# Expert gate and up products as three F32R products of split weights and rows

### What does this kernel compute?

```python
xn = layernorm(x)
x = x + banded_attention(xn) + ffn0(xn)
xn = layernorm(x)
x = x + full_attention(xn) + ffn1(xn)

# ffn0: router softmax, the best two experts, their weights normalised
output = output + combine[:, e] * ((silu(flat @ Wg[e]) * (flat @ Wu[e])) @ Wd[e])   # 128 -> 512 -> 128
# ffn1: router softmax, the best expert, capacity 640
expert_out = relu(dispatched @ w1 + b1) @ w2 + b2                                   # 128 -> 512 -> 128
```

### Which lines change?

Gate, up and the layer 1 up weights are split into a high part in F32R and the rest, and so is each transposed tile (high on ScalarE, rest on VectorE). Each fp32 product of `experts` becomes three F32R products. In layer 0 GpSimd splits the weights in 16 pieces during the banded attention, the pieces go to `gu_parts` in DRAM, and the parts (8 MB) are loaded after the last row scatter: the high parts into their own buffer, the rest over `xnT` and `xn_all`. The down weights, loaded there before, are now loaded at the start of the expert stage. In layer 1 the second layer norm splits the up weights with its `split` option; their parts are loaded during the last attention batch, and the down weights alone at the start of the stage. Also, `combine` works in 4 chunks in place of 8, and in the banded attention VectorE's `invert` comes ahead of `normalise`.

```diff
@@ banded_attention, sync @@
+            def store_parts(piece, done):
+                sp.wait_ge(gu_low, ONE + done)
+                alone(sp)
+                for part, half in ((0, gu_hi), (1, gu_lo)):
+                    sp.dma_start(gu_parts[piece, :, part, :].rearrange("a p n -> p (a n)"), half.bitcast(F32)).then_inc(gu_stored, 16)
             with sp.Fori(0, B) as b:
                 for g in range(G):
                     weights = qkv_parts[g]
+                    piece = b * G + g
+                    if g:
+                        store_parts(bass.ds(piece - 1, 1), piece)
+                    alone(sp)
+                    sp.dma_start(gu_raw, gu[:, bass.ds(piece, 1), :].rearrange("p a n -> p (a n)")).then_inc(gu_loaded, 16)
...
+                store_parts(bass.ds(b * G + G - 1, 1), b * G + G)
+            sp.wait_ge(gu_stored, ONE + 2 * 16 * B * G)
+            sp.wait_ge(scatter.sent, B * G * scatter.each)
             sp.wait_ge(xn_lo_ready, ONE + 2 * B)
             for dst, src in ahead:
                 sp.dma_start(dst, src).then_inc(ahead_loaded, 16)
@@ banded_attention, gpsimd @@
                     if u % 8:
                         scatter.step(pool, b * G + u // 8)
+                    else:
+                        piece = b * G + u // 8
+                        pool.wait_ge(gu_loaded, ONE + (piece + 1) * 16)
+                        pool.wait_ge(gu_stored, ONE + piece * 32)
+                        alone(pool)
+                        nc.gpsimd.tensor_copy(gu_hi, gu_raw).then_inc(gu_high, 1)
+                        pool.wait_ge(gu_high, ONE + piece + 1)
+                        nc.gpsimd.tensor_tensor(gu_lo, gu_raw, gu_hi.bitcast(F32), ALU.subtract).then_inc(gu_low, 1)
@@ banded_attention, vector @@
-                    for stage, m in ((normalise, s - 3), (invert, s - 2), (mask_scores, s), (add_out, s - 4), (keep_turned, s - 1)):
+                    for stage, m in ((invert, s - 2), (normalise, s - 3), (mask_scores, s), (add_out, s - 4), (keep_turned, s - 1)):
@@ combine @@
-    NC = NT // 4
+    NC = 4
@@ experts @@
+            for dst, src in early:
+                sp.dma_start(dst, src).then_inc(loaded, 16)
+            if early:
+                sp.wait_ge(loaded, ONE + 16 * len(early))
             for dst, src in loads:
                 sp.dma_start(dst, src).then_inc(loaded, 16)
...
-            if loads:
-                pe.wait_ge(loaded, ONE + 16 * len(loads))
-            if ahead:
-                ahead_loaded, loads_ahead = ahead
-                pe.wait_ge(ahead_loaded, 16 * loads_ahead)
+            if early:
+                pe.wait_ge(loaded, ONE + 16 * len(early))
+            ahead_loaded, loads_ahead = ahead
+            pe.wait_ge(ahead_loaded, 16 * loads_ahead)
...
-                    ins = nc.tensor.matmul(ps[:, 1 + 2 * j, :], xT[:, 1 - j, :], row(w_gate, up_of), start=True, stop=True)
-                    if swiglu:
-                        ins = nc.tensor.matmul(ps[:, 2 + 2 * j, :], xT[:, 1 - j, :], row(w_up, up_of), start=True, stop=True)
+                    for bank, w in ((1 + 2 * j, w_gate), (2 + 2 * j, w_up)) if swiglu else ((1 + 2 * j, w_gate),):
+                        for k, (part, of) in enumerate(((0, 0), (0, 1), (1, 0))):
+                            ins = nc.tensor.matmul(ps[:, bank, :], xT[:, 1 - j, part, :], row(w[of], up_of), start=k == 0, stop=k == 2)
...
+                    if at == 0:
+                        pe.wait_ge(loaded, ONE + 16 * (len(early) + len(loads)))
...
-                    nc.scalar.copy(xT[:, j, :], ps[:, 0, 0:P]).then_inc(xT_ready, 1)
+                    nc.scalar.copy(xT[:, j, 0, :], ps[:, 0, 0:P]).then_inc(xT_parts, 1)
...
+                    dve.wait_ge(xT_parts, ONE + 2 * s + 1)
+                    nc.vector.tensor_tensor(xT[:, j, 1, :], ps[:, 0, 0:P], xT[:, j, 0, :].bitcast(F32), ALU.subtract).then_inc(xT_parts, 1)
@@ full_attention @@
+        @block.sync
+        def _(sp):
+            sp.wait_ge(xnb_ready, ONE + B)
+            sp.wait_ge(scatter.sent, B * scatter.each)
+            for dst, src in ahead:
+                sp.dma_start(dst, src).then_inc(ahead_loaded, 16)
@@ build @@
-        ahead = pairs(weights0) + [(t["down0"], src["down0"])]
+        ahead = [(gu_hi[:].bitcast(F32), high(gu_parts)), (xnT_rows, low(gu_parts[0:E])), (xn_rows, low(gu_parts[E:]))]
...
-                t["ident"], sb, ps, sem, alone, ahead=(ahead_loaded, len(ahead)))
+                t["ident"], sb, ps, sem, alone, pairs(["down0"]), (), (ahead_loaded[0], len(ahead)))
...
-                   zero=rows_in[1:] + rows_out[1:], plan=plans[0], rows=by_token(rows_out[0], 2))
+                   zero=rows_in[1:] + rows_out[1:], plan=plans[0], rows=by_token(rows_out[0], 2),
+                   split=(src["up1"].rearrange("p e f -> p (e f)").rearrange("p (g n) -> p g n", g=G), up_parts))
...
-                t["ident"], sb, ps, sem, alone, pairs(["up1", "bup1", "down1", "bdown1"]))
+                t["ident"], sb, ps, sem, alone, pairs(["down1"]), pairs(["bup1", "bdown1"]), (ahead_loaded[1], len(ahead)))
```

More of the change, by code:

```diff
@@ L88, in layer_norm @@
     first_loaded, rest_loaded, zero_ready = sem(name + "first_loaded"), sem(name + "rest_loaded"), sem(name + "zero_ready")
-    added, measured, var_ready, rooted = sem(name + "added"), sem(name + "measured"), sem(name + "var_ready"), sem(name + "rooted")
+    added = sem(name + "added") if plan else None
+    measured, var_ready, rooted = sem(name + "measured"), sem(name + "var_ready"), sem(name + "rooted")
     aggregated, rstd_ready, xn_ready = sem(name + "aggregated"), sem(name + "rstd_ready"), sem(name + "xn_ready")
@@ L92, in layer_norm @@
     ps_l = ps[:, 2, 0:NT * E].rearrange("p (t e) -> p t e", e=E)
-    bias_out, skip_ready = sem(name + "bias_out"), sem(name + "skip_ready")
+    if values_out:
+        bias_out, skip_ready = sem(name + "bias_out"), sem(name + "skip_ready")
     if split:
@@ L97, in layer_norm @@
         w_src, w_parts = split
-        w_raw, w_hi, w_lo = sb(name + "w_raw", [P, G, QKV]), sb(name + "w_hi", [P, G, QKV], F32R), sb(name + "w_lo", [P, G, QKV], F32R)
+        w_shape = [P, G, w_src.shape[2]]
+        w_raw, w_hi, w_lo = sb(name + "w_raw", w_shape), sb(name + "w_hi", w_shape, F32R), sb(name + "w_lo", w_shape, F32R)
     def tiles(i, n=1):
@@ L228, in layer_norm, with banded_attention @@
     return rest_loaded, 16 * (len(rest) + len(zero) + (2 * G if split else 0))
-def banded_attention(nc, x, xnT, qkv_parts, ahead, ahead_loaded, wo, biases, cos, sin, mask, ident, scatter, sb, ps, sem, alone):
+def banded_attention(nc, x, xnT, qkv_parts, gu, gu_stage, gu_parts, ahead, ahead_loaded, wo, biases, cos, sin, mask, ident, scatter, sb, ps, sem, alone):
     sem, start = count_from_one(nc, sem)
@@ L260, in banded_attention @@
     ctx_summed, scale_ready, ctxT_ready = sem("a0_ctx_summed"), sem("a0_scale_ready"), sem("a0_ctxT_ready")
+    gu_loaded, gu_high, gu_low, gu_stored = sem("a0_gu_loaded"), sem("a0_gu_high"), sem("a0_gu_low"), sem("a0_gu_stored")
+    gu_raw, gu_hi, gu_lo = gu_stage[:, 0, :].bitcast(F32), gu_stage[:, 1, :], gu_stage[:, 2, :]
     out_ready, out_added, recip_done = sem("a0_out_ready"), sem("a0_out_added"), sem("a0_recip_done")
@@ L745, in __init__ @@
         self.nc, self.xn_all, self.plan, self.rows, self.last, self.tiles, self.alone, self.top = nc, xn_all, plan, rows, last, tiles, alone, top
+        self.each = 16 * tiles * top
         self.xn, self.index, self.slots = sb(name + "xn", [P, top, tiles, RW]), sb(name + "index", [P, top, tiles], U32), slots
@@ L777, in tiles @@
     def tiles(c):
-        return slice(4 * c, 4 * c + 4)
+        return slice(c * (NT // NC), (c + 1) * (NT // NC))
     with nc.Block() as block:
@@ L797, in experts @@
 def experts(nc, name, steps, rows_in, rows_out, last, expert, w_gate, w_up, w_down, b_up, b_down, ones, ident, sb, ps, sem, alone,
-            loads=(), ahead=None):
+            loads, early, ahead):
     zero_sem = sem
     sem, start = count_from_one(nc, sem)
-    xt, xT = sb(name + "xt", [P, UNROLL, RW]), sb(name + "xT", [P, 2, P])
+    xt, xT = sb(name + "xt", [P, UNROLL, RW]), sb(name + "xT", [P, 2, 2, P], F32R)
     tags, tag = sb(name + "tags", [P, UNROLL, 2], U32), sb(name + "tag", [P, 2, 2], U32)
@@ L811, in experts @@
     tagged, tag_ready = sem(name + "tagged"), sem(name + "tag_ready")
-    x_turned, xT_ready = sem(name + "x_turned"), sem(name + "xT_ready")
-    up_ready, act_ready, h_ready = sem(name + "up_ready"), sem(name + "act_ready"), sem(name + "h_ready")
+    x_turned, xT_parts = sem(name + "x_turned"), sem(name + "xT_parts")
+    up_ready, h_ready = sem(name + "up_ready"), sem(name + "h_ready")
+    act_ready = sem(name + "act_ready") if w_up is not None else up_ready
     h_turned, hT_ready, y_ready = sem(name + "h_turned"), sem(name + "hT_ready"), sem(name + "y_ready")
@@ L863, in _ @@
                     pe.wait_ge(x_loaded[at], ONE + (i + 1) * 16)
```

(52 more changed lines are left out.)

### What does the profiler show before the change?

How to read it: one execution, slowest core, us unless ns; L and a number is a source line. 1 busy time by engine, 2 the same in 40 slices (tenths; PEclk the granted TensorE clock), 3 DMA queues, 4 the chain that set the end, 5 groups by cost and what they waited for, 6 DMA issues and landing times. The chain is left out here.

```text
span 2272.2 us, 47120 instructions
## 1 busy us (share of the span) xinstructions
PE 1981.4 (87%) x14064; PEld 1264.8 (56%) x14065; DVE 1480.7 (65%) x3375; ACT 1266.8 (56%) x3071; POOL 668.9 (29%) x661
## 2 busy tenths in 40 slices
PE   4399999999999989999436999999999999997794
PEld 4288788788888876666322433433343334332573
DVE  5577767777767763333547887877877787871343
ACT  1166666665666654444101676766777677776342
POOL 2254435444454422333125113122212311300232
PEclk6699999999999999999656899999999999999897
DMA  9110011101011301111520000000000000000213
GB/s 278 47 57 31 30 31 48 38 30 31 30 48 38 140 12 34 40 41 40 149 53 10 1 1 1 1 12 1 1 1 12 1 1 1 11 1 17 90 39 93
DMA packets 73125, 87.54 MB, mean 39 GB/s; under 512 B 8847, under 2 KB 60952, under 8 KB 72146
## 3 DMA queue, kind: packets, MB, share of 16 engines
q1 hardware_dynamic: 65938, 72.05, 10.9%
q0 software_dynamic: 6976, 12.84, 1.7%
HBM read 54.61 MB, written 31.68 MB: 38 GB/s over the span
## 5 line engine op out<-in xcount | busy, mean ns | idle before, releaser
L1422 ACT ACTIVATE a_probT<-ps 128x512 f32<-128x512 f32 x1024 | 544.9, 600 | 257.2 <-PE ps L1256 256.2
L1316 DVE TENSOR_REDUCE a_halfmax<-ps 128x2 f32<-128x1024 f32 x512 | 601.4, 1220 | 119.8 <-PE ps L1203 116.2
L1256 PE MATMUL ps<-a_qm,a_padded 64*128 64x512 f32 x1024 | 363.2, 446 | 9.2 <-ACT a_probT L1422 6.8
L1256 PEld LDWEIGHTS ps<-a_qm,a_padded 64*128 64x128 f32 x1024 | 161.5, 187 | 304.8 <-ACT a_probT L1422 271.3
L561 ACT ACTIVATE a_prob<-a_masked,a_negmax 128x256 f32<-128x256 f32 (+1 forms) x512 | 249.4, 489 | 141.2 <-DVE a_negmax L495 139.2
L1203 PE MATMUL ps<-a_padded,a_qs 64*128 64x512 f32 x1024 | 285.7, 477 | 46.0 <-DVE a_halfmax L1316 23.8
L1266 PE MATMUL ps<-a_probT,a_vaug 128*32 128x512 f32 x2048 | 275.4, 610 | 0.7 <-ACT a_probT L1422 0.7
L338 POOL TENSOR_TENSOR a_qk<-a_rope 128x512 f32<-128x512 f32 x128 | 163.0, 1286 | 293.3 <-DVE a_rope L478 285.2
L1143 POOL TENSOR_SCALAR a_padded<-a_ks,strip 128x512 fp32r<-128x512 f32 x64 | 99.4, 1565 | 495.4 <-ACT a_ks L1377 495.4
L382 PE MATMUL ps<-a_xn_hi,a_w_qk 128*128 128x512 f32 x512 | 199.5, 432 | 31.3 <-DMA a_w_qk<-qkv_parts 20.6
L844 POOL DMA_INDIRECT rows_out<-e_y,e_tag x120 | 116.8, 973 | 285.1 <-DMA rows_out<-e_y,e_tag 153.3
(11 more groups left out here) (196 smaller groups left out, 3508.2 us busy)
## 6 DMA issues: line engine op xcount, KB each, us to landing
a_w_qk<-qkv_parts SPq DMA_DIRECT2D x16, 1024.0 KB, 5.3
e_xt<-rows_in SPq DMA_DIRECT2D x120, 65.0 KB, 1.8
rows_in<-n_zeros SPq DMA_DIRECT2D x1, 4940.0 KB, 36.7
a_w_v<-qkv_parts SPq DMA_DIRECT2D x16, 256.0 KB, 3.1
up<-in_up SPq DMA_DIRECT2D x2, 2048.0 KB, 14.3
n_got<-rows_out SPq DMA_DIRECT2D x16, 256.0 KB, 5.4
rows_in<-n_zeros SPq DMA_DIRECT2D x1, 2860.0 KB, 21.0
n_w_raw<-in_qkv SPq DMA_DIRECT2D x1, 2560.0 KB, 9.2
```

The source lines that it names most:

```text
L1256: nc.tensor.matmul(line_bank(n), padded[rows, k % G, HEADS[i] % 2, kt * P:(kt + 1) * P], qm[rows, k % 2, qc * CH:(qc + 1) * CH], start=Tru ...
L1316: nc.vector.tensor_reduce(halfmax[:, k % 2, t, pair::2, c], banks, AX.X, ALU.max, negate=True).then_inc(dve_free, 1)
L1422: nc.scalar.activation(probT[:, u % NPB, :], line_bank(n), ACT.Exp, scale=HD1 ** -0.5).then_inc(line_free, 1)
```

### How fast was the old version?

| what | value |
|---|---|
| median of three runs | 2273.33 us |
| profiled execution, its time / its span | 2273.95 us / 2272.2 us |
| TensorE (PE) / VectorE (DVE) busy in the span | 1981.4 us (87%) / 1480.7 us (65%) |
| ScalarE (ACT) / GpSimd (POOL) busy in the span | 1266.8 us (56%) / 668.9 us (29%) |
| 900 to 1080 us (experts of layer 0): PE busy, granted clock | 180.00 of 180.00 us, 1.00 |
| 1100 to 1180 us (second layer norm, routing): DVE busy, DMA | 49.14 of 80.00 us, 141 GB/s |
| 2160 to 2210 us (experts of layer 1): PE busy, granted clock | 49.58 of 50.00 us, 1.00 |

### What was predicted before the run?

TensorE sets the first expert stage's pace until the scatter loop caps it at about 3.06 us a step. The terms -8 + 5 - 5 + 7 - 6 = -7 us gave about 2267 us, range 2252 to 2281 us.

### Did it help?

The kernel now needs 0.62% more time.

The changed kernel takes 2288.17 us (median of five runs, 2287.41 to 2292.12) against 2273.33 us before. The ratio is 1.0062 with a 95% interval of 1.0047 to 1.0076: it is slower by about 15 us, outside the forecast range of 2252 to 2281 us. The profiled execution took 2289.09 us, its span 2287.3 us.

What follows compares the result with a forecast made beforehand.

Steps and rivals of the forecast that it cites:

- The wait for the raw weights: Second layer norm: ScalarE waits after the first chunk for 2 MB of raw up weights behind 4 MB of rows, +7 us.
- The split on GpSimd in its idle time: Around the stages: GpSimd's splitting of the weights should hide in its idle time; no term in the sum.
- The order of reciprocal and normalisation: First attention: the reciprocal ahead of the normalisation removes part of a 4.5 us wait per 330 us, some 6 us in all.
- The experts: TensorE's step falls 0.32 us to 2.84, but the scatter loop caps the first stage at 3.06: -8 us; second gains nothing.
- The loads around the expert stages: Down weights ahead of the first expert stage's row tiles, +5 us; second expert stage waits for 2 MB less, -5 us.
- the first term: Start of the first expert stage: 2 MB of down weights load ahead of its row tiles in the queue, +5 us.
- The way to the slow side that was named: Parts not in place at the attention's end, scatter loop as slow as the old step: about 2282 us; 0.26 for slower.
- hide behind zeroing and routing: Around the stages: stores of the split parts should hide behind zeroing and routing; no term in the sum.
- the 24 us by which TensorE's work was forecast to shrink: First expert stage, 76 steps: the saving without the scatter loop's cap, of which about 8 us were expected.

### Why was the prediction wrong?

The main cause of the 15 us is the split of the layer 1 up weights inside the second layer norm: that layer norm with its routing grew from 68.0 to 86.1 us, and the whole kernel from 2273.3 to 2288.2 us. With the high copies moved behind the last chunk the stage took 76.6 us and the kernel 2279.5 us; with the low subtractions cut to 16 columns besides, 74.2 us and 2277.8 us. The forecast was 7 us less (which makes 2266.3 us and not the 2267 us that it gave), the result 15 us more. Of these 22 us the second layer norm makes 11, the first attention 12 and its start 4; the second attention took 3.7 us less than before, and the stages left nearly cancel.

- *The wait for the raw weights: right mechanism, too small a term.* The prediction gave 7 us to ScalarE standing in front of the second chunk's root until the 2 MB of raw weights behind the 4 MB of rows have landed. The root came 11.4 us later. The 12.04 us that the prediction took for the load of 4 MB were the queue engine's issue of the 16 row loads; the rows were in place only some 17 us after the first issue. In the changed kernel that issue took 13.11 us, so the weights' load was issued at 1125.74 us, 14.0 us into the stage, and ScalarE's first copy began at 1135.14 us, 9.4 us later.
- *"The split on GpSimd in its idle time": this step failed.* It was idle time for GpSimd and not for VectorE. In the layer norm each subtraction of 1024 columns takes 2.33 us, and four scalings on VectorE beside it took 2.92 us in place of 1.11 us; three chunks grew by 6.6 us together, and with the subtractions cut to 16 columns they were back at 5.17 us. In the first attention, where the prediction saw a gain of 6 us, the split of gate and up lengthened a group from 44.8 to 45.17 us (44.78 us with the split cut to 16 columns), 3.5 us over the ten groups that can be compared. The attention was 5.9 us longer in all; the other 2.4 us lie within the spread between traces, 760.0 to 764.9 us with the whole split in place. The Trainium skill, page "SBUF — State Buffer", section "Who interferes with whom", states it: GpSimd and VectorE share a pair of ports, taken for a whole instruction, and a VectorE instruction with two SBUF inputs, or in a 2-port mode, as operations of a tensor with a scalar can be, waits for it. The trace agrees: the key subtraction (two SBUF inputs) took up to 1.70 us in place of 0.69 us, the addition of a constant to four numbers a row 1.77 in place of 0.17 us, and the aggregates of the statistics, with one input, 0.38 us as ever. The runs show that VectorE waits while GpSimd subtracts; which port it waits for no run shows.
- *The order of reciprocal and normalisation: this step failed.* The forecast was that putting the reciprocal first removes part of a wait of 4.5 us per 330 us of the first attention, some 6 us in all. The wait stayed 4.5 us, seven times, and is now for the normalised context in place of the reciprocal: VectorE does both, one after the other, ahead of the same products. With the old order put back the wait was 4.5 us again, for the reciprocal, and the groups stayed at 45.1 to 45.3 us.
- *A start that was overlooked.* The first piece of gate and up is issued ahead of the first projection weights in the same queue: their load goes out at 84.80 us in place of 83.31 us and the first product starts at 92.77 us in place of 88.86 us, 3.9 us for which the prediction had nothing. That the piece ahead of it costs them is read from the order of the queue; no run took it away.
- *The experts: right.* The prediction said that TensorE's step falls by 0.32 us, that the scatter loop caps the first stage at about 3.06 us a step, a gain of 8 us, and that the second stage gains nothing. The steps went from 3.16 to 3.08 us (6.4 us in 75 of them) and the second stage from 131.50 to 131.28 us. With two of the three products left out TensorE idled for 57.5 us and 75 steps still took 229.4 us. Gate and up themselves take 1.49 us and not the 1.40 us that were worked out, which changes nothing under this cap.
- *The loads around the expert stages: right, the first term somewhat large.* +5 and -5 us were forecast; the distances to the first scatter went from 11.48 to 14.52 us (+3.0) and from 21.08 to 15.86 us (-5.2).
- *The way to the slow side that was named is not the one that was taken.* The prediction put 2282 us on parts that are not in place when the attention ends and a scatter loop as slow as the old step. The parts were in place: at the start of the first expert stage TensorE waits once, 10.6 us, for its row tiles, which queue behind the down weights. And the loop came down to 3.08 us.
- *The stores of the parts "hide behind zeroing and routing": true only while something later ends the layer norm.* In the changed kernel the chunks end last. Once the copies stand behind the last chunk and the chunks are back at their old pace, the routing waits for the split's own remains: the last subtraction and the store of its result (8.9 us of idle time on VectorE), or, with the subtractions cut, the issue of the last stores (6.6 us).

Open: the second attention was 921 to 926 us in the changed kernel and the six runs made from it, against 924.95 us in one execution before. The length before lies inside the spread of the others, so the 3.7 us of the table are not shown to come from the change. A kernel with the up weights not split in the layer norm at all was not run.

### What carries over to other kernels?

Before a faster product is bought, see which loop sets the step: here a scatter that waits for the one before it held the step at 3.08 us, and only 6 of the 24 us by which TensorE's work was forecast to shrink could be had. Preparation put on an idle engine still has three prices to look for: the engine that has to wait while it runs, the order of the queue that its loads join, and the end of the block that has to wait for it. Look for each on the critical engine of the stage that it is put into, not on the engine that does it.

### What did the runs show of the hardware that was not expected?

- The addition of a constant to 128x4 numbers on VectorE took 1.77 us in place of 0.17 us when it met a GpSimd subtraction; the aggregates of the statistics beside the same subtraction took 0.38 us as ever.
- 16 loads of 256 KB took the queue engine 13.1 us to issue, 0.8 us each, and stores of 512 KB took 1.2 us each when several followed each other, against 0.33 us for the first. The load behind the 16 was issued only when they were, 14.0 us into its stage.
- The scatter of 128 rows on GpSimd is busy for 0.97 us and has landed 2.2 us after its start; the next one, which waits for that, starts some 0.9 us later. The Trainium skill, page "DMA: Bandwidth & Descriptors", section "Anatomy of one DMA — SWDGE (gpsimd) path", puts most of about 2 us a transfer down to the receipt of the write. The 2.2 us from start to landing agree with that length; how they divide no run here shows.
